# A two-layer graph network on one core: transposed adjacency units kept in a memory scratch, and all product units split

### What is the reference?

```python
def _lap_mul(A, x):
    d = 1.0 / jnp.sqrt(jnp.sum(A, axis=-1))
    return d[:, None] * (A @ (d[:, None] * x))

# first layer, x = relu(layernorm(x)), k = 4
z = leaky_relu(_lap_mul(A, x) @ W1 + b1, 0.1)
d2 = sq[:, None] + sq[None, :] - 2.0 * (z @ z.T)      # sq = sum(z*z)
S = jnp.exp(-jnp.sqrt(jnp.maximum(d2, 0.0) + 1e-10) / 2.0)
S = jnp.where(ranks < k, S, 0.0)                      # 4 nearest of each row
out = _lap_mul(S + A, x) @ W2 + b2
# the kernel's answer
h = relu(layernorm(x));  x = x + first_layer(h, adj)
h = relu(layernorm(x));  x = x + (h @ W_self.T + (adj @ h) @ W_neigh.T + b)
```

### What does the change do?

Part a now transposes all 64 units of the matrix, the ones above the diagonal too, into a ring of seven buffers, and SyncE stores each (1 MB, 8 KB a partition) to a scratch in memory, `transposed`. Part b and both products load transposed units from there, with one transfer a unit, into eight slots laid over `araw`; DVE transposes nothing there. Part b multiplies from the loaded slots. In both products every unit is split: ACT copies it to a float32r high half, DVE subtracts for the low half in place, and PE does three float32r matmuls a tile. The left operands are split too (`y_hi`, `y_lo`, `h_hi`, `h_lo`).

```diff
+    at = nc.dram_tensor("transposed", (GROUPS, GROUPS, P, U * GI), F32).ap()
...
+        ring = araw[:].rearrange("p a m k -> p (a m k)").rearrange("p (j u k) -> p j u k", j=GROUPS, u=U)
+        ring_lo = araw_r[:]
+        ring_hi = tr_r[:]
+        units_t = [tr[:, i] for i in range(TSLOTS - 1)] + [z[:, i] for z in units_z for i in range(2)]
+        UT = len(units_t)
...
+            def keep_unit(n):
+
+                g, c, half, _ = units_a[n]
+                sp.wait_ge(t_ready, n + 1)
+                sp.dma_start(at[g, c * CHUNK_UNITS + half], flat(units_t[n % UT])).then_inc(at_out[n % UT], DMA)
...
+                else:
+                    sp.wait_ge(t_used, TILES_A + sum(u[-1] for u in units_b[:n - GROUPS + 1]))
+                k0 = (first - half * U) * GI
+                sp.dma_start(flat(ring[:, slot, 0:tiles]), at[g, c * CHUNK_UNITS + half, :, k0:k0 + tiles * GI]).then_inc(a_in[slot], DMA)
...
+            def load_unit(g2, j, place=None):
...
+                sp.dma_start(flat(ring[:, j]), src).then_inc(a_in[j], DMA)
+
+            for n in range(len(units_a)):
+                keep_unit(n)
+            for i in range(UT):
+                sp.wait_ge(at_out[i], STORED[i])
+            for n in range(len(units_b)):
+                load_upper(n)
...
+            def split_high(g2, place, j=None):
...
+                wait_alone(act, a_in[j], g2 * DMA + (B_IN + DMA))
+                act.activation(ring_hi[:, place % TSLOTS], ring[:, j], ACT.Copy).then_inc(hi_done, 1)
...
+            def unit(n):
+
+                g, c, half, _ = units_a[n]
+                if n >= UT:
+                    v.wait_ge(at_out[n % UT], n // UT * DMA)
+                    if used_after[n - UT]:
+                        v.wait_ge(t_used, used_after[n - UT])
+                transposed(units_t[n % UT], c, half * UNIT_COLS, U).then_inc(t_ready, 1)
...
+            def split_low(g2, place, j=None):
+
+                j = place if j is None else j
+                wait_alone(v, hi_done, g2 * GROUPS + (place + 1))
+                v.tensor_tensor(ring_lo[:, j], ring[:, j], ring_hi[:, place % TSLOTS].bitcast(F32), ALU.subtract).then_inc(lo_done, 1)
...
-                for i in range(U):
-                    ins = pe.matmul(acc[bank], src[:, j * U + i], tr[:, j % TSLOTS, i],
-                                    start=j == 0 and i == 0, stop=j == GROUPS - 1 and i == U - 1)
-                ins.then_inc(t_used, 1)
+            def unit(g2, j, bank, hi, lo, place=None, tiles=range(U)):
+
+                place = j if place is None else place
+                if 0 in tiles:
+                    pe.wait_ge(lo_done, g2 * GROUPS + (place + 1))
+                for i in tiles:
+                    t = j * U + i
+                    t_hi, t_lo = ring_hi[:, place % TSLOTS, i], ring_lo[:, j, i]
+                    pe.matmul(acc[bank], hi[:, t], t_lo, start=place == 0 and i == 0, stop=False)
+                    pe.matmul(acc[bank], lo[:, t], t_hi, start=False, stop=False)
+                    ins = pe.matmul(acc[bank], hi[:, t], t_hi, start=False, stop=place == GROUPS - 1 and i == U - 1)
+                if U - 1 in tiles:
+                    ins.then_inc(u_used, 1)
```

More of the change, by code:

```diff
@@ L168, in gnn_kernel @@
         const_st = sem("const_st")
-        a_in = [sem(f"a_in{i}") for i in range(SLOTS)]
+        a_in = [sem(f"a_in{i}") for i in range(GROUPS)]
+        at_out = [sem(f"at_out{i}") for i in range(UT)]
+        u_used = sem("u_used")
         a_first_in = [sem(f"a_first_in{i}") for i in range(SLOTS)]
@@ L210, in gnn_kernel @@
         y_lo_done = sem("y_lo_done")
+        h_hi_done = sem("h_hi_done")
         hi_done = sem("hi_done")
@@ L270, in gnn_kernel @@
[L270 to L291, removed]
@@ L292, in gnn_kernel @@
-        USED1 = tiles1
+        part_a = [(g, c) for g in range(GROUPS) for c in range(CHUNKS)]
+        UNITS = GROUPS * GROUPS
+        units_a = []
+        for g, c in part_a:
+            for half in range(CHUNK_UNITS):
+                units_a.append((g, c, half, min(max(g - half * U, 0), U)))
+        used_after = []
+        for *_, tiles in units_a:
+            used_after.append(tiles + (used_after[-1] if used_after else 0))
+        TILES_A = used_after[-1]
+        STORED = [sum(n % UT == i for n in range(len(units_a))) * DMA for i in range(UT)]
@@ L293, in gnn_kernel @@
+        units_b = []
+        for g in reversed(range(GROUPS - 1)):
+            for c in range(CHUNKS):
+                for half in range(CHUNK_UNITS):
+                    first = max(g + 1, half * U)
+                    if first < half * U + U:
+                        units_b.append((g, c, half, first, half * U + U - first))
+        assert len(units_b) % GROUPS == 0
+        B_IN = len(units_b) // GROUPS * DMA
+        USED1 = TILES_A + sum(u[-1] for u in units_b)
         F1 = [GROUPS - 1] + list(reversed(range(GROUPS - 1)))
-        PER_LOAD = QD * DMA
+        PER_LOAD = QD * SPREAD * DMA
@@ L297, in gnn_kernel @@
         GATHER = U * TOPK * DMA
+        STORE = QD * DMA
         CONSTS = 1 + QD
@@ L305, in gnn_kernel @@
         consumed = []
[L306 to L309, removed]
+        n_dve = n_act = 0
+        for n, (g, c) in enumerate(part_a):
             n_act += act_sums(g, c)
             n_dve += not act_sums(g, c)
[L312 to L315, removed]
+            consumed.append((n_dve, n_act))
         ends = [0]
@@ L348, in wait_alone @@
             eng.wait_ge(signal, value)
[L350 to L371, removed]
-                if n >= SLOTS:
[L373 to L394, removed]
+        def load_first(gp):
+            for n, (g, c) in enumerate(part_a):
+                if n >= SLOTS:
+                    gp.wait_ge(t_ready, CHUNK_UNITS * (n - SLOTS + 1))
+                    gp.wait_ge(diag_ready, n - SLOTS + 1)
+                    gp.wait_ge(part_dve, consumed[n - SLOTS][0])
+                    gp.wait_ge(part_act, consumed[n - SLOTS][1])
+                for quarter_pair in ((0, 2), (1, 3)):
+                    for first in range(SPREAD):
+                        for q in quarter_pair:
+                            gp.dma_start(araw[R * q + first:R * q + R:SPREAD, c],
+                                         adj_v[q, first:R:SPREAD, g, :, c * CHUNK_COLS:(c + 1) * CHUNK_COLS]).then_inc(a_first_in[c], DMA)
@@ L429, in _ @@
                 keys_store(1 + n)
-                load(sp, n, 0, n * CHUNK_COLS, CHUNK_COLS, ALL)
+                for half in range(CHUNK_UNITS):
+                    load_unit(0, n * CHUNK_UNITS + half)
             with sp.Fori(1 + SLOTS // 2, TILES // 2) as pair:
@@ L444, in _ @@
                 sp.dma_start(table_v[q], hs[R * q:R * q + R]).then_inc(table_out, DMA)
[L446 to L454, removed]
+            with sp.Fori(1, GROUPS) as g2:
+                for j in range(GROUPS):
+                    load_unit(g2, j)
+            for j in range(GROUPS):
+                load_unit(GROUPS, j)
+            for place, j in enumerate(EVENS_FIRST):
+                load_unit(GROUPS + 1, j, place)
             with sp.Fori(GROUPS + 2, 2 * GROUPS) as g2:
-                load_group(g2)
+                for j in range(GROUPS):
+                    load_unit(g2, j)
             for p in range(2):
@@ L683, in finish_first @@
                 act.wait_ge(zt_mm, k + 1)
+                if k == 0:
+                    for i in range(UT):
+                        act.wait_ge(at_out[i], STORED[i])
                 act.activation(zt_hi_g[:, g], ps_t.rearrange("p (u q s) -> p u q s", u=U, q=QD), ACT.Copy)
@@ L729, in _, with evacuate @@
             act.activation(tmp32[:], tmp32[:], ACT.Sqrt).then_inc(deg2_root, 1)
-            def evacuate(g, bank, base_unit, base_z):
-                act.wait_ge(t_used, g * GROUPS + (base_unit + GROUPS))
+            for j in range(GROUPS):
+                act.wait_ge(y_ready, GROUPS + j + 1)
+                act.activation(y_hi[:, j * U:j * U + U], ys[:, j * U:j * U + U], ACT.Copy).then_inc(y_hi_done, 1)
+            def evacuate(g, bank, done, base_z):
+                act.wait_ge(u_used, g * GROUPS + (done + GROUPS))
                 act.wait_ge(z_mm, g + base_z)
@@ L758, in finish_second, with group_second @@
                 act.activation(flat(t_st[:]), ps_t, ACT.Copy).then_inc(zt_ev, 1)
-            def group_second(g, i):
-                load_high(g + 1, 0, 1, 2)
-                finish_second(g - 1)
-                evacuate(g, i, USED1, GROUPS)
-            load_high(1, 0, 1, 2, 3)
-            evacuate(0, 0, USED1, GROUPS)
-            group_second(1, 1)
-            with act.Fori(1, GROUPS // 2 - 1) as pair:
-                for i in range(2):
-                    group_second(pair * 2 + i, i)
-            for i in range(2):
-                group_second(GROUPS - 2 + i, i)
-            finish_second(GROUPS - 1, False)
-            load_high(GROUPS + 1, 0, 1, 2, 3)
+            def group_second(g, i, first=0, prev=None, before=None):
```

(103 more changed lines are left out.)

237 lines of the change are left out of this document (87 added, 150 removed).

### Where does the old version spend its time?

The page is one execution under the profiler, slowest core; times in us unless marked ns, Lnnn a source line. Parts: engine busy times, 40 slices in busy tenths (PEclk is TensorE's granted clock), DMA queues, the critical chain, the costliest instruction groups (busy, mean ns, idle before and its releaser), DMA issues.

```text
span 1475.9 us, 12647 instructions
## 1 busy us (share of the span) xinstructions
PE 1063.8 (72%) x3170; PEld 606.6 (41%) x3170; DVE 870.8 (59%) x888; ACT 406.8 (28%) x997; POOL 773.0 (52%) x1076
## 2 busy tenths in 40 slices
PE   0327277787979885999991878888776637778588
PEld 0113133333434564777771334443332314445355
DVE  3335363565856465999996657575665525545453
ACT  1425346560301252555551000000000011212121
POOL 9999989796432032444443265545343013535454
PEclk9957678798989897999996999889898868989889
DMA  9999999999999587344348999999998399999892
GB/s 197 250 207 230 199 240 189 221 220 209 206 197 215 124 171 184 131 153 164 131 153 167 229 240 238 220 247 214 216 234 200 83 204 219 228 221 227 208 254 68
DMA packets 227462, 291.67 MB, mean 198 GB/s; under 512 B 35936, under 2 KB 192864, under 8 KB 227424
## 3 DMA queue, kind: packets, MB, share of 16 engines
q0 software_dynamic: 56320, 110.41, 33.9%
q1 hardware_dynamic: 98528, 113.72, 30.2%
q10 hardware_dynamic: 72576, 67.12, 20.2%
HBM read 251.07 MB, written 39.85 MB: 197 GB/s over the span
## 4 chain that ended last, share of the span: by engine, by line
DMA 27%; PE 22%; POOL 16%; DVE 13%; issue 8%; ACTq 8%; ACT 3%; SPq 2%; DVEq 0%; POOLq 0%
DMA araw<-in_adj_dram 23%; POOL araw L366 12%; DVE tr L851 5%; ACTq L359 5%; PE ps L1262 3%; PE ps L1263 3%; PE ps L1264 3%; PE ps L1265 3%; DMA t_st<-keys_scratch,block_row 3%; PE ps L1169 3%; PE ps L1318 2%; PE ps L1280 2%; ACTq L781 2%; POOL sq_rows L602 2%; DVE out_t L1059 2%
## 5 line engine op out<-in xcount | busy, mean ns | idle before, releaser
L851 DVE STREAM_TRANSPOSE tr<-araw 128x2048 f32<-128x2048 f32 (+3 forms) x244 | 441.2, 1838 | 314.3 <-DMA araw<-in_adj_dram 213.4
L1280 PE MATMUL ps<-tr,ys 128*128 128x512 f32 x512 | 257.1, 659 | 92.9 <-DVE tr L851 51.2
L366 POOL DMA_DIRECT2D araw<-in_adj_dram x512 | 302.1, 599 | 17.3 <-DVE tr L851 10.4
L1169 PE MATMUL ps<-tr,ys 128*128 128x512 f32 x448 | 236.3, 678 | 49.3 <-DVE tr L851 49.1
L602 POOL TENSOR_TENSOR sq_rows<-tr,zt_lo 128x2048 fp32r<-128x2048 f32 x28 | 126.8, 4538 | 161.9 <-ACT zt_lo L787 161.9
L1280 PEld LDWEIGHTS ps<-tr,ys 128*128 128x128 f32 x512 | 105.7, 213 | 230.2 <-issue 177.6
L712 ACT ACTIVATE araw<-ps,nsq 128x1024 f32<-128x1024 f32 x128 | 142.9, 1117 | 135.7 <-PE ps L1265 109.4
L1169 PEld LDWEIGHTS ps<-tr,ys 128*128 128x128 f32 x448 | 92.9, 216 | 167.6 <-issue 106.6
L561 POOL DMA_INDIRECT zt_lo<-neighbour_table,idx_st x128 | 130.3, 1018 | 46.0 <-issue 41.1
L1262 PE MATMUL ps<-sq_rows,pick 128*128 128x512 f32 x256 | 104.2, 407 | 33.6 <-POOL zs_lo L478 19.5
L634 ACT ACTIVATE ps<-araw 128x256 f32<-128x256 f32 x304 | 111.4, 366 | 34.0 <-DMA araw<-in_adj_dram 28.9
(11 more groups left out here) (139 smaller groups left out, 1112.9 us busy)
## 6 DMA issues: line engine op xcount, KB each, us to landing
araw<-in_adj_dram SPq DMA_DIRECT2D x136, 512.0 KB
araw<-in_adj_dram POOLq DMA_DIRECT2D x528, 128.0 KB, 9.8
araw<-in_adj_dram ACTq DMA_DIRECT2D x120, 512.0 KB
keys_scratch<-araw SPq DMA_DIRECT2D x64, 512.0 KB, 3.6
araw<-in_adj_dram POOLq DMA_DIRECT2D x32, 256.0 KB, 11.3
araw<-in_adj_dram POOLq DMA_DIRECT2D x16, 448.0 KB, 16.5
araw<-in_adj_dram POOLq DMA_DIRECT2D x16, 384.0 KB, 17.7
araw<-in_adj_dram POOLq DMA_DIRECT2D x16, 320.0 KB, 11.6
```

The costliest lines, as they stand in the source:

```text
L366: gp.dma_start(araw[R * q + first:R * q + R:SPREAD, slot], adj_v[q, first:R:SPREAD, g, :, c0:c0 + CHUNK_COLS]).then_inc(a_first_in[slot], DMA)
L851: return v.transpose(out.rearrange("p t (m s) -> p t m s", s=R), src)
L1169: pe.matmul(acc[bank], ys[:, c * GROUPS + first + i], ring1[:, (k + i) % RING1], start=start and i == 0, stop=stop and i == tiles - 1).the ...
L1280: ins = pe.matmul(acc[bank], src[:, j * U + i], tr[:, j % TSLOTS, i], start=j == 0 and i == 0, stop=j == GROUPS - 1 and i == U - 1)
```

### How long did it take before?

| | |
|---|---|
| median of 3 runs | 1475.06 us (1473.88 to 1479.02) |
| the profiled execution's own time | 1477.74 us |
| its span in the trace | 1475.9 us, mean granted clock 0.873 |
| PE busy | 1063.8 us (72%) |
| DVE busy | 870.8 us (59%) |
| ACT busy | 406.8 us (28%) |
| POOL busy | 773.0 us (52%) |
| read from HBM, written | 251.07 MB, 39.85 MB, 197 GB/s over the span |
| DVE transposes of a whole unit | 159, mean 2.295 us |

### Did it help?

Faster: a run takes 7.0% less time than it did.

The changed kernel took 1373.83 us (median of 4 runs, 1371.15 to 1381.56) against 1477.04 us before (1473.88 to 1485.16): ratio 0.9302, 95% interval 0.9247 to 0.9357. The forecast was 1410 us, 1350 to 1470. The profiled execution took 1372.63 us, its span is 1370.6 us.

The account below looks back on a forecast made before the run. The prediction took transfers to bound the kernel in three places, the first pass and both products. It summed 1475 + 150 - 10 + 8 - 125 - 88 = 1410 us, range 1350 to 1470 us.

Parts of the forecast that it names:

- Forecast +150 us for part a: First pass: 67 MB of added stores cost about 169 us at 397 GB/s; with possible savings, 150 us more.
- Forecast 10 us less: Second part, 132 us with 115 us of PE busy: stays bound by PE and gets 10 us shorter.
- 8 us were added for the wait on the last stores and for splitting the left operand: Around the second part: waiting for the last stores and splitting y add 8 us.
- the search's own term: Search stage: the prediction's sum has no term for a change in it.
- The reason given for the products: Both products: each loads 67 MB in large pieces at about 397 GB/s, taking 169 us.
- Forecast 30 us a group, 240 us: Second product: 30 us a group with the finishing chains, 240 us for 365.
- the claim of a gain of 125 us: Second product: 125 us less, from 365 to 240 us.
- Forecast 26 us a group, 208 us: Third product: 26 us a group, 208 us for 296, 88 us less; PE's 256 tiles cost 185 us.
- The split: Both products: three matmuls a tile, 0.24 us each, 185 us; DVE's subtraction costs close to the 2.3 us transpose it replaces.
- The forecast's way to a slower kernel: Stores cost 169 us or more, products take 38 us a group at PE's lower clock: about 1580 us; slower, chance 0.15.

### Why was the prediction nearly right in sum, and what it was wrong about?

The main cause of the gain: the products' loads stopped being the limit, as each now goes to all 128 partitions in one transfer of a whole unit (4 tiles, 1 MB), where it went to 32 partitions. They moved 232 GB/s of busy time in the kernel before and 382 GB/s after; the two products fell from 659 to 479 us. With the old manner of loading put back (1 KB pieces, 32 partitions a transfer) and everything else of the change kept, with no transposes in the products, the loads fell to 203 GB/s, ACT's copies waited 179 us for them in the second product, the products took 722 us and the kernel 1634.9 us. That run loads somewhat worse than the kernel before did (256 KB a transfer on one queue, for 512 KB on two). The full-width run with pieces and transfers of the same size moved 314 GB/s, but read other addresses: from one partition to the next the pieces lie 16 KB apart in both, those of one partition 8 MB apart at full width and 4 MB at 32 partitions. That is not separated from the width, though full width gave 314 GB/s with 1 KB pieces side by side too. That full-width loads would do as much with DVE's transposes still in the products wasn't tried.

The stores. Forecast +150 us for part a, by adding 67 MB at 397 GB/s to a stage whose DMA engines were full. Right in kind, 17 us too high: part a grew by 133 us. With an eighth of each unit stored it ended at 372 us instead of 486 us, DVE as busy as before. The stores took 171 us of engine time, near the 169 us forecast, yet the loads beside them took 280 us instead of 316 us.

Part b. Forecast 10 us less, from 132 to 122 us. It did take 122 us, but the length before was misread: it was 148.5 us with PE busy for 124. Afterwards PE was busy for 116 of 122 us, so gaps went; which part of the change took them out wasn't tried.

The search. The forecast gives it no term, so it put its change at nothing; 8 us were added for the wait on the last stores and for splitting the left operand. The splitting cost about that: PE's first matmul of the second product came 1 us after DVE's multiplication of `hs`, and without the split 9 us before it. The wait for the stores cost PE nothing that shows, as it went from part a to part b without a gap. But the search's own term failed: the stage lost 32 us. In the kernel before DVE stood 33.5 us waiting for the candidates' gathers, three times, up to 14.5 us, each time just after loads for the second product were issued; in the changed kernel that wait is gone. DVE was busy for 258 us of the stage in both kernels, and its idle time fell from 57 to 25 us. The run with the old manner of loading took 302 us here for 283 us, and DVE waited 18.4 us for those gathers again, so the manner of loading accounts for some 19 of the 32 us. What makes up the rest wasn't tried.

The reason given for the products: "large pieces" move 397 GB/s. This step failed, though its rate came out near (382), by luck: the row that it was read from was of stores (the search's keys, 512 KB each, to memory from all 128 partitions), so it differed from the old loads in direction and width as well as in the size of the pieces. With pieces of 1 KB, side by side in memory and sent to all partitions, the kernel took 1375.6 us, the same time, at 314 GB/s; with pieces 16 KB apart from partition to partition, in four transfers a unit of 128 partitions each, it took 1376.8 us, also at 314 GB/s. The size of the pieces is worth 382 against 314 GB/s and nearly hides behind the engines (10 us in the two products); the width in partitions is worth 314 against 203 and doesn't. The Trainium skill, page "SBUF — State Buffer", section "Door 1: The DMA port swizzle", says that partitions 0 to 31 reach only 8 of the 16 ports through which transfers enter, and gives 189 GB/s for them and 328 GB/s for 128 partitions at 1 MB. The traces agree with that rule: 203 GB/s of busy time for 32 partitions a transfer and 314 GB/s for 128, both in transfers of 256 KB.

The second product. Forecast 30 us a group, 240 us; it took 273 us. This term was mis-sized, and with it went the claim of a gain of 125 us, taken from a stretch that ended 38 us late: the gain was 52 us. Two things were left out. First, the groups take 34 us each, not 30, with PE busy for 27 us of that and DVE for 26. PE stands idle 65 of 273 us, waiting for DVE's subtractions; ACT, which makes the copies for them, stands 98 us in seven waits for a step of a group's finishing that DVE has to do. Second, DVE waited 18.5 us once, for the first group's gathers. With 12 of 16 gathers of each group gone, that wait was gone and the stage 15 us shorter, but a group still took 34 us. So POOL, the busiest engine, isn't what alone holds the groups, though with all gathers it issues them without a pause too. That the place of the finishing steps among the copies and subtractions holds them fits the waits, but no run moved these steps. The issue of a gather on POOL went from 1.02 to 1.50 us on the mean, as DVE now subtracts where it transposed; without the split it was 1.02 us again. Single issues took 1.9 to 2.2 us while subtractions ran. The Trainium skill, page "SBUF — State Buffer", section "SBUF: two separate sides", says that DVE and GpSimd share one port pair, and that a DVE operation with two SBUF inputs locks out a GpSimd operation that reads SBUF. By that rule the issues, if they read their indices from SBUF while they run, would wait behind the subtractions, and the traces agree in direction; that the port is what they waited for, no run here shows.

The third product. Forecast 26 us a group, 208 us, with PE at 185 us; it took 206 us, PE busy for 189. This term held.

The split. The forecast made it part of the gain. It isn't, on the whole: with plain float32 matmuls from the same slots the kernel took 1348.2 us, ratio to the kernel before 0.9195 (0.9139 to 0.925) against 0.9302 (0.9247 to 0.9357) with it. Stage by stage the split costs 45 us in the second product (273 against 228) and gives 30 us in the third (206 against 236), 15 us in all; of the 31 us between the two profiled executions, 14 lie in part a, which has no split.

The forecast's way to a slower kernel, with products at 38 us a group on the lower clock and 1580 us in all, didn't come: they took 34 and 26 us a group, and the granted clock was 0.88 in the second and 0.97 in the third.

The sum came out at 1410 us for 1373.8 us because errors cancelled: products 33 us too good, part a 17 us too bad, and part b and the search 57 us too bad, the 8 us for stores and splitting with them.

### What carries over to other kernels?

When a load runs with the DMA engines full and its rate is low, look at how many partitions one transfer reaches before blaming the size of its pieces; here transfers of the same size and number moved 314 GB/s at full width and 203 at a quarter of it. Take the rate for a forecast from a row of the same direction and width. A copy kept in memory costs its bytes where the engines are full (133 us for 67 MB) and pays if it is read more than once in a form that loads fast. An engine can be the busiest and yet not alone set the pace: compare the time from group to group with and without its work. Split to float32r where PE is the limit and ACT and DVE have little else to do, as in the third product, and not where their other steps stand between copy and subtraction, as in the second; plain in the second and split in the third wasn't tried here.

### What did the runs show of the hardware that was not expected?

- The rate of a load goes with the partitions that one transfer reaches: four transfers of 256 KB in 1 KB pieces moved 314 GB/s to 128 partitions each and 203 GB/s to 32 each.
- Pieces that lie 16 KB apart in memory from partition to partition moved no slower than pieces side by side (314 GB/s both) when a unit came in four transfers; in one transfer of 1 MB they moved 294 GB/s and the kernel took 1416.9 us for 1376.8 us. Why one transfer is worse here is open.
- Loads took less engine time beside stores than alone: 280 us for 67.30 MB beside 66.6 MB of stores, 300 us for 67.35 MB beside an eighth of them, 316 us for 68.73 MB alone.
- POOL's issue of a gather took 1.02 us beside DVE's transposes, 1.02 us beside no such work and 1.50 us on the mean beside DVE's subtractions of two tensors, while those stayed at 2.30 us.
- Plain float32 matmuls held the granted clock at 1.00 through 464 us of products, where the split ones had 0.88 and 0.97.
